# Cross-attention and tree layer: the fp16 halves of x and of the context are transposed by DMAs instead of by TensorE

### Which function is being tuned?

```python
def attention(x_q, ctx, W_Q, b_Q, W_K, b_K, W_V, b_V, W_O, b_O):
    Q = (x_q @ W_Q + b_Q).reshape(B, L, H, dk).transpose(0, 2, 1, 3)
    K = (ctx @ W_K + b_K).reshape(B, S, H, dk).transpose(0, 2, 1, 3)
    V = (ctx @ W_V + b_V).reshape(B, S, H, dk).transpose(0, 2, 1, 3)
    scores = einsum('bhld,bhsd->bhls', Q, K) / sqrt(dk)
    ctx = einsum('bhls,bhsd->bhld', softmax(scores), V)
    return ctx.transpose(0, 2, 1, 3).reshape(B, L, H * dk) @ W_O + b_O

def tree(x, Wq, routers, leaf_values, Wout_w, Wout_b):
    gate = sigmoid((x @ Wq.T) @ routers.T)         # 255 nodes of a binary tree
    leaf_prob = leaf_probs(gate)                   # 256 products along the paths
    return (leaf_prob @ leaf_values) @ Wout_w.T + Wout_b

x = x + attention(layernorm(x), ctx_1024, ...)
x = x + tree(layernorm(x), ...)
```

### What does the change do?

The 16 transposes of a tile on TensorE and the two copies of their results out of PSUM are left out (only the last tile's context is still done so). In their place the sync engine issues two DMA transposes per tile, from SBUF to SBUF, each of 128 x 1024 fp16. The halves of x and of the context, and the transposed context, get two buffers. The projection of a tile runs in groups 2 and 3 of the second tile after it, and Q for the tile two ahead in groups 0 and 1. VectorE's residual comes a tile later, its statistics of x a tile earlier, and its low half of Q in group 3 and no longer in group 0 of the next tile. Loads of x and of weights for later go to ScalarE's queue.

```diff
-        bq_s = xnh[:, 1, 0, :]
-        ones16 = xnh[:, 1, 1, 0:P]
+        bias_room = sb("bias_room", [P, D + P], F16)
+        bq_s = bias_room[:, 0:D]
+        ones16 = bias_room[:, D:D + P]
-        cxh = sb("cxh", [P, 2, D], F16)
-        cxT = v_room[:, 0].rearrange("p a n -> p (a n)")
+        cxh = sb("cxh", [P, 2, 2, D], F16)
+        cxT = [v_room[:, 1 - n].rearrange("p a n -> p (a n)") for n in range(2)]
...
+            def turn_x(i, par):
+
+                wait(sp, xnl_done, i + 1)
+                sp.sem_inc(x_go, 1)
+                sp.dma_start_transpose(xT[:, par].rearrange("p (c t) -> p c t", t=P),
+                                       xnh[:, par].rearrange("p a n -> p (a n)")).then_inc(xT_in[par], 16)
+
+            def turn_ctx(i, par):
+
+                wait(sp, cxl_done, 2 * i + 2)
+                sp.sem_inc(ctx_go, 1)
+                sp.dma_start_transpose(cxT[par].rearrange("p (c t) -> p c t", t=P),
+                                       cxh[:, par].rearrange("p a n -> p (a n)")).then_inc(cxT_in[par], 16)
+
             def stack_queries(t, par):
 
                 wait(sp, ql_done, t + 1)
                 sp.dma_start(q_rows[par], qh[:]).then_inc(q_out, 16)
+                if has(t, 2):
+                    turn_x(t + 2, par)
                 wait(sp, q_out, 16 * t + 16)
                 for at, a in enumerate((0, 1, 0)):
                     sp.dma_start(qs[rows_of(at), par].rearrange("p r g t -> p r (g t)"),
...
+            def moves(i, par):
+                if has(i, 0, -1) and not (isinstance(i, int) and i == NT):
+                    turn_ctx(i - 1, 1 - par)
+                if has(i, 2):
+                    stack_queries(i + 2, par)
+            moves(1, 1)
+            with sp.Fori(1, NT // 2 - 2) as j:
                 for par in range(2):
-                    stack_queries(2 * j + par, par)
+                    moves(2 * j + par, par)
+            for i in range(NT - 4, NT):
+                moves(i, i % 2)
...
-            def x_T(i, par):
...
             def q_chunks(i, par, ms):
                 if ms[0] == 0:
-                    wait(pe, xT_ready, i + 1)
+                    wait(pe, xT_in[par], turned(i, par))
                     wait(pe, ql_done, i)
...
-                    if g == 0 and has(i, -2):
-                        project(i - 2, [2, 3])
-                    if g == 1 and has(i, 3):
-                        x_T(i + 3, 1 - par)
-                    if g == 1 and has(i, 2):
+                    if g == 0 and has(i, 2):
...
                         q_chunks(i + 2, par, [0, 1])
-                    if g == 2:
-                        if has(i, -1):
-                            ctx_T(i - 1, 0)
-                            ctx_T(i - 1, 1)
-                        if has(i, 2):
-                            q_chunks(i + 2, par, [2, 3])
+                    if g == 1 and has(i, 2):
+                        q_chunks(i + 2, par, [2, 3])
...
-                    if g == 3 and has(i, -1):
...
-                        project(i - 1, [0, 1])
...
+                    if g >= 2 and has(i, -2):
+                        if isinstance(i, int) and i == 2:
+                            pe.wait_ge(lo_set[WO_], (2, KC)[g - 2])
+                        project(i - 2, par, [[0, 1], [2, 3]][g - 2])
...
-                    if g == 2 and has(i, 4):
-                        aggregate(i + 4)
+                    if g == 3 and has(i, 5):
+                        aggregate(i + 5)
...
-                    if g == 3 and has(i, 4):
-                        normalise(i + 4)
...
-                    if g == 0 and has(i, 1):
-                        q_low(i + 1)
+                    if g == 3 and has(i, 2):
+                        q_low(i + 2)
...
-                    if g == (0 if isinstance(i, int) and i >= NT - 1 else 2) and has(i, -2) and not (isinstance(i, int) and i > NT):
-                        residual(i - 2)
+                    if g == 0 and has(i, -3) and not (isinstance(i, int) and i >= NT):
+                        residual(i - 3)
                     if g == 1 and has(i, 4):
-                        stats(i + 4)
+                        normalise(i + 4)
+                    if g == 2 and has(i, 5):
+                        stats(i + 5)
...
-            def x_T_out(i, par):
-                wait(act, xT_mm, i + 1)
-                wait(act, q_mm, i - 1)
-                nc.scalar.activation(xT[:, par, :].bitcast(F32), xT_bank.bitcast(F32), ACT.Copy).then_inc(xT_ready, 1)
...
-                    if g == 2 and has(i, 0, -1):
-                        ctx_T_out(i - 1)
```

More of the change, by code:

```diff
@@ L170, in build @@
         k_out, q_out, ks_in = sem("k_out"), sem("q_out"), sem("ks_in")
+        x_go = sem("x_go")
+        xT_in = [sem("xT_in0"), sem("xT_in1")]
+        ctx_go = sem("ctx_go")
+        cxT_in = [sem("cxT_in0"), sem("cxT_in1")]
         qs_in = [sem("qs_in0"), sem("qs_in1")]
@@ L175, in build @@
             "stats_done", "aggr_done", "veps_done", "rstd_done", "xn_done", "xnh_done", "xnl_done", "xb_done"))
-        xT_mm, xT_ready, q_mm, qh_done, ql_done = (sem(n) for n in (
-            "xT_mm", "xT_ready", "q_mm", "qh_done", "ql_done"))
+        q_mm, qh_done, ql_done = (sem(n) for n in ("q_mm", "qh_done", "ql_done"))
         s_mm, max_done, sub_done, exp_done, pT_mm, pTh_done, pTl_done, pv_mm = (sem(n) for n in (
@@ L222, in stacked, with turned @@
             return 16 * STACK // 2 * (t - par) + 16 * STACK
+        def turned(i, par):
+            return 8 * (i - par) + 16
         def max_room(n):
@@ L227, in max_room @@
                     bank[:, 0, GS:GS + 160], bank[:, 7, 0:256])[n]
-        xT_bank = bank[:, 0, :].bitcast(F16)
         q_bank = bank[:, 6, :]
         out_bank = bank[:, 7, :]
-        def ctx_bank(i):
-            return bank[:, 6 if isinstance(i, int) and i == NT - 1 else 5, :].bitcast(F16)
+        last_bank = bank[:, 6, :].bitcast(F16)
         def iterations_a(eng, body, body_b):
@@ L247, in iterations_a @@
                 body(TPB + par, par, 1, par)
-            with eng.Fori(TPB // 2 + 1, NT // 2 - 2) as j:
+            with eng.Fori(TPB // 2 + 1, NT // 2 - 3) as j:
                 for par in range(2):
                     body(2 * j + par, par, 1, 1)
-            for i in range(NT - 4, NT + 1):
+            for i in range(NT - 6, NT + 1):
                 body(i, i % 2, 1, 1)
@@ L321, in _ @@
             sp.wait_ge(lo_set[K_], 1)
+            turn_x(0, 0)
             sp.dma_start(k_rows, khl[:].rearrange("p a c s -> p a (c s)")).then_inc(k_out, 16)
@@ L327, in _, with values_to_columns @@
                              ).then_inc(ks_in, 16)
[L328 to L332, removed]
+            turn_x(1, 1)
+            stack_queries(0, 0)
+            stack_queries(1, 1)
+            def values_to_columns(b):
                 sp.wait_ge(lo_set[V_], b + 1)
@@ L342, in _ @@
                         s0 += n
[L343 to L350, removed]
+            sp.wait_ge(vd_ones, 1)
+            values_to_columns(0)
+            stack_queries(2, 0)
+            values_to_columns(1)
+            sp.wait_ge(vd_in[1], 16 * VD_MOVES)
+            def moves(i, par):
[5 more added lines that the diff above has]
+            with sp.Fori(1, NT // 2 - 2) as j:
                 for par in range(2):
-                    stack_queries(2 * j + par, par)
+                    moves(2 * j + par, par)
+            for i in range(NT - 4, NT):
+                moves(i, i % 2)
             def body(j, par, q):
@@ L427, in scores @@
                 wait(pe, sub_done, n - 1)
-                if isinstance(i, int) and (i, g) == (0, 0):
-                    pe.wait_ge(xT_ready, 3)
-                if g == 2:
-                    wait(pe, xT_ready, min(i + 4, NT) if isinstance(i, int) else i + 4)
                 if isinstance(i, int) and (i, g) == (TPB, 0):
@@ L458, in pv @@
                     wait(pe, cx_done, 2 * i + g // 2 - 1)
-                if g == 2:
-                    wait(pe, cxT_ready, i)
                 for c in range(RC):
@@ L498, in ctx_T @@
                 wait(pe, cxl_done, 2 * i + half + 1)
-                if half == 0:
-                    wait(pe, cx_done, 2 * i + 2)
                 for a in range(2):
@@ L504, in ctx_T, with project @@
                         at = (a * KC + k) * P
-                        mm = nc.tensor.transpose(ctx_bank(i)[:, at:at + P], cxh[:, a, k * P:(k + 1) * P], ident16[:])
+                        mm = nc.tensor.transpose(last_bank[:, at:at + P], cxh[:, 1, a, k * P:(k + 1) * P], ident16[:])
                 if half == 1:
                     mm.then_inc(cxT_mm, 1)
-            def project(i, ks):
+            def project(i, par, ks):
                 if ks[0] == 0:
-                    wait(pe, cxT_ready, i + 1)
+                    if isinstance(i, int) and i == NT - 1:
+                        pe.wait_ge(cxT_ready, 1)
+                    else:
+                        wait(pe, cxT_in[par], turned(i, par))
```

(80 more changed lines are left out.)

7 lines of the change are left out of this document (1 added, 6 removed).

### What did one profiled run look like?

The page is one execution under the profiler, slowest core; times in us unless marked ns, Lnnn a source line. Parts: engine busy times, 40 slices in busy tenths (PEclk is TensorE's granted clock), DMA queues, the critical chain, the costliest instruction groups (busy, mean ns, idle before and its releaser), DMA issues.

```text
span 525.5 us, 15651 instructions
## 1 busy us (share of the span) xinstructions
PE 462.9 (88%) x5490; PEld 364.4 (69%) x5490; DVE 418.9 (80%) x978; ACT 308.8 (59%) x589; POOL 173.2 (33%) x278
## 2 busy tenths in 40 slices
PE   4589499899999999998999999987975888898894
PEld 4268478777888888886887887875544666666661
DVE  0857288788999989898889989878637899998974
ACT  1424386567677676686667667655626567556740
POOL 2342174334435435334444444512110111111100
PEclk9889789999999999999999999999989899999999
DMA  8941476521221221211221221221000012111123
GB/s 266 383 138 60 102 287 237 184 71 50 70 80 50 82 68 50 94 59 52 71 80 50 70 80 50 70 78 56 2 1 0 2 80 81 81 62 59 80 81 120
DMA packets 35264, 47.78 MB, mean 91 GB/s; under 512 B 8397, under 2 KB 24781, under 8 KB 34332
## 3 DMA queue, kind: packets, MB, share of 16 engines
q1 hardware_dynamic: 34936, 47.30, 26.4%
q10 hardware_dynamic: 292, 0.01, 0.0%
HBM read 29.89 MB, written 17.09 MB: 89 GB/s over the span
## 4 chain that ended last, share of the span: by engine, by line
PE 51%; DVE 18%; DMA 13%; issue 7%; ACT 6%; SPq 3%; POOL 1%; DVEq 0%; ACTq 0%
PE bank L492 11%; PE bank L516 10%; PE bank L450 7%; DMA wk_f<-q_rows 5%; DMA q_rows<-qh 5%; PE bank L663 5%; PE bank L633 4%; PE bank L464 4%; DVE wv_f L1008 3%; PE bank L437 2%; SPq L317 2%; DVE st L967 2%; DVE wk_f L982 2%; PE bank L480 2%; PE bank L505 2%
## 5 line engine op out<-in xcount | busy, mean ns | idle before, releaser
L492 PE MATMUL bank<-xT,wq_s 128*128 128x128 f16 x1536 | 102.8, 223 | 0.0
L492 PEld LDWEIGHTS bank<-xT,wq_s 128*128 128x128 f16 x1536 | 94.3, 100 | 0.0
L516 PE MATMUL bank<-wo_s,v_room 128*128 128x512 f16 x384 | 93.2, 379 | 0.7 <-ACT v_room L1101 0.7
L826 DVE TENSOR_REDUCE mx<-bank 128x4 f32<-128x308 f32 x128 | 60.6, 474 | 32.1 <-PE bank L437 29.6
L840 DVE TENSOR_TENSOR pT<-bank,pT 103x384 f16<-103x384 f32 x128 | 69.8, 545 | 16.1 <-ACT pT L1090 15.0
L1084 ACT ACTIVATE pr<-df,dq 128x308 f32<-128x308 f32 x128 | 70.5, 550 | 20.1 <-DVE df L834 19.3
L1090 ACT ACTIVATE pT<-bank 103x384 f16<-103x384 f32 x128 | 62.4, 488 | 33.3 <-PE bank L450 32.2
L450 PE MATMUL bank<-ident,pr 128*103 128x128 f32 x384 | 71.1, 294 | 10.8 <-ACT pr L1084 8.3
L1239 POOL TENSOR_TENSOR xnh<-xn,xnh 128x512 f16<-128x512 f32 x32 | 37.6, 1174 | 108.6 <-ACT xnh L1073 108.6
L1248 POOL TENSOR_TENSOR cxh<-cx,cxh 128x256 f16<-128x256 f32 x64 | 42.9, 670 | 76.4 <-ACT cxh L1096 76.4
L834 DVE TENSOR_TENSOR df<-bank,mx 128x308 f32<-128x308 f32 x128 | 60.3, 471 | 4.4
(11 more groups left out here) (111 smaller groups left out, 784.9 us busy)
## 6 DMA issues: line engine op xcount, KB each, us to landing
wk_f<-q_rows SPq DMA_DIRECT2D x96, 128.0 KB, 2.5
q_rows<-qh SPq DMA_DIRECT2D x32, 256.0 KB, 2.0
out_x<-wk_f SPq DMA_DIRECT2D x15, 512.0 KB, 2.6
xs<-in_x SPq DMA_DIRECT2D x7, 1024.0 KB, 6.8
wk_f<-in_W_K SPq DMA_DIRECT2D x4, 256.0 KB, 4.9
wq_f<-in_W_Q SPq DMA_DIRECT2D x1, 1024.0 KB, 8.6
xs<-in_x SPq DMA_DIRECT2D x2, 512.0 KB, 10.1
wv_f<-in_W_V SPq DMA_DIRECT2D x1, 1024.0 KB, 11.2
```

The source lines that it names most:

```text
L492: mm = nc.tensor.matmul(q_bank[:, m * P:(m + 1) * P], wq_s[:, w, k, m * P:(m + 1) * P], xT[:, par, at:at + P], start=False, stop=(n == 2 a ...
L516: mm = nc.tensor.matmul(out_bank, cxT[:, at:at + P], wo_s[:, w, k, :], start=(k == a == w == 0), stop=(k == KC - 1 and w == 1))
L826: nc.vector.tensor_reduce(mx[:, g % 2, :], s_of(g), AX_X, ALU.max).then_inc(max_done, 1)
```

### How fast was the old version?

| | before |
|---|---|
| median of three runs | 534.01 us |
| the profiled execution | 527.3 us, span 525.5 us |
| TensorE busy (matmuls) | 462.9 us, 88% |
| VectorE busy | 418.9 us, 80% |
| ScalarE busy | 308.8 us, 59% |
| GpSimd busy | 173.2 us, 33% |
| chain that ended last | TensorE 51%, VectorE 18%, DMA 13%, issue 7%, ScalarE 6% |

### Faster or slower?

New time over old: 0.9683, so faster.

The changed kernel took 509.07 us (median of four runs, 507.4 to 512.47) beside 530.71 us before (median of four, 524.93 to 534.66; the 534.01 us above are the median of three of them). The ratio is 0.9683, with a 95% interval of 0.9588 to 0.9778. The profiled execution took 507.4 us, its span is 505.6 us.

The account below looks back on a forecast made before the run. It took TensorE to bound the attention tiles, with VectorE's 9.0 us as the floor after the change. 534 us minus 15 for steady tiles plus 1 for the drain gave 520; it said 519 us, range 503 to 560.

Parts of the forecast that it names:

- TensorE bounds the tile, and loses 0.9 us: Attention part: TensorE is the limit; without two blocks of eight transposes its 9.8 us per tile fall to about 8.9.
- 10.0 us per tile: Attention part before the change: ten copies of Q by ScalarE in 100 us, so a tile takes about 10.0 us.
- VectorE's busy 9.0 us are the floor, and with gaps a tile takes 9.4 to 9.5 us: Attention tiles: VectorE keeps all its work, so its 9.0 us become the floor; with present gaps 9.4 to 9.5 us.
- The term of the sum, 15 us: Attention part: 0.55 us saved in each of some 28 steady tiles, 15 us in all.
- The new place of Q's low half only pays for the DMA transpose in the loop: Q's loop: VectorE's half comes in the same group as ScalarE's, shortening the loop by about 2 us against the added transpose.
- The round trip of 7.0 us: Q's way through DRAM before the change, from write start to last read landed: 7.0 us; the next copy waits for it.
- A transpose that costs the queue up to 2 us fits: Sync queue: no row prices the DMA transpose of 256 KB; at up to 2 us of queue time Q's loop still fits.
- the way to slower: Q's loop: transposes of 4 us or more make it 11.3 us a tile, 573 us total; slower by over 2% had 0.30.
- The drain costs 1 us, the rest stays: End of attention: projection a tile later adds perhaps 1 us to the drain; the second part, the tree layer, stays unchanged.

### Why was the prediction right, and where it was wrong?

**The cause.** The kernel became faster because two things were done together. TensorE was freed of 16 transposes per tile, 0.9 us of a stream that filled the tile of 9.70 us (a tile is 128 tokens); and two chains that close at or just under that length were eased, so that the tile could follow the stream down to 8.72 us. Each half alone gave nothing: the old kernel with 14 of the 16 transposes left out took 529.65 us, the changed kernel with 16 idle transposes put back 526.64 us, against 527.76 us for the kernel before in the same runs; both together took 509.07, where the kernel before took 530.71. The forecast expected the gain from TensorE's saving alone and gave the new order only the part of keeping the queue from doing harm; that the saving came through at all is owed to the order, so its direction is right in part by luck. The loads that moved to ScalarE's queue were not tried by themselves; they are in the 526.64 us too, and bring nothing there.

**The two chains.** The first is Q's way: copy on ScalarE, low half on VectorE, write to DRAM, three reads, and only then the next copy. In the kernel before it takes the whole tile, 9.71 us, of which 3.65 pass from the copy until VectorE comes to the low half, and ScalarE waits 0.90 us for the reads; with 14 transposes left out it still takes 9.51 us. The second is the context's: with the transposes left out, TensorE stood before the one that remained until GpSimd had made the low half of the context, 0.44 us per tile. In the kernel before it has no such wait. With 14 transposes left out and Q's copy waiting for the write alone the old order took 516.55 us; with only the context's transposes moved behind a part of Q 528.05 us; with both 506.69 us, 8.92 us per tile, and TensorE busy without a gap. The change eases the same two: the low half of Q starts 1.90 us after the copy (156.97 to 158.87), and the projection has a tile more of time, so that TensorE waits for nothing between 130 and 200 us. How much each of the two gives within the changed kernel was not measured.

**TensorE bounds the tile, and loses 0.9 us.** Right as to the size: 16 transposes put back into the changed kernel cost 0.89 us per tile. After the change TensorE is busy for 50.00 of 50 us, and taking most of the statistics off VectorE left the tile at 8.72 us. Before the change it was not the only limit: 0.8 us less on TensorE (14 transposes left out) gave 0.13 us per tile, as Q's way closed at the same length. The forecast took 10.0 us per tile from ten copies of Q in 100 us; that stretch holds three long tiles of 10.3 to 11.1 us, and a steady one takes 9.70.

**VectorE's busy 9.0 us are the floor, and with gaps a tile takes 9.4 to 9.5 us.** This is the step that failed. The tile takes 8.72 us with all of VectorE's work in it. VectorE was busy for 49.13 / 50 x 8.72 = 8.57 us of it, and for 45.77 / 50 x 9.70 = 8.88 us in a tile before. One by one its instructions of a tile add up to about 10.0 us in both traces; busy time is their union, and neighbours overlap (one of 0.55 us starts at 156.27, the next at 156.73). Pressed, they overlapped more here, so that the same work filled less time. With TensorE's bias matmuls left out (0.23 us) the tile was 8.66 us and VectorE waited for nothing, the nearest thing to its floor that the runs show. The term of the sum, 15 us, was therefore too small: 24.5 us were gained between the eighth tile's write of Q and the last.

**The new place of Q's low half only pays for the DMA transpose in the loop.** Near in its size, wrong in its weight. It was forecast as a cut of about 2 us that keeps the queue from doing harm; it measured 1.75 us (3.65 to 1.90). But the new places are more than a safeguard: with the DMA transposes and the old places of Q, its low half, the projection and the residual the kernel took 559.6 us, 9.90 us per tile, and ScalarE waited 2 us per tile for the reads. Which of these places matters most was not tried. The round trip of 7.0 us that the forecast read for Q, from write to last read landed, is that of a disturbed tile, whose reads took 4.12 us; in a steady tile the next copy starts 5.35 us after the write. The context's chain was not seen at all.

**A transpose that costs the queue up to 2 us fits.** Right: it held the queue for 1.25 to 1.3 us and landed after 3.1 us, and no steady tile waited for one. The one between Q's write and its reads hardly lengthens the loop, since the queue waits there for the write anyway: 2.28 us from write to first read against 2.03 before. So the way to slower, 4 us each and 573 us in all, didn't come. The Trainium skill (Advanced Engine Details and Errata, section X-Bar Transpose (TRN2)) says that such transposes are as fast as regular DMAs and expects 350 to 400 GB/s; by that, 256 KB would move in about 0.7 us, an estimate from the page. The trace has less: DMA share times tile went from 0.21 x 9.70 = 2.0 us to 0.55 x 8.72 = 4.8 us, so each of the two transposes takes about 1.4 us of all 16 engines, some 190 GB/s, an estimate from these shares. Here the measurement decides.

**The drain costs 1 us, the rest stays.** Nearly: 1.8 us at the end, and 2.8 us in the first eight tiles, which was not forecast. There loads, the reads of Q and transposes meet in the DMA engines: between 60 and 105 us the three reads of Q took 4.6 us to land where they took 2.5 before, and a transpose of x took 6.0 us. TensorE's granted clock was also lower there, 0.74 against 0.92 between 60 and 100 us, while it was busy for 77% of the time against 87%. Which of these lost the 2.8 us, and whether the clock is cause or consequence, wasn't tested.

So 519 us was forecast and 509.07 measured. The sum itself gave 534 - 15 + 1 = 520. Against it the steady gain was larger by 9.5 us, and the losses at both ends by 3.6 us (2.8 and 0.8); the median before turned out at 530.71 and not 534.01 us, which takes off 3.3; that makes 510.8. The last 1.7 us lie between single executions and medians: the two profiled executions differ by 19.9 us, the medians by 21.6.

### What carries over to other kernels?

Before work is taken off the engine that is full, look for the loops that close just under its period, by following one buffer from its write to its next write: here 9.51 us of Q and a wait for the context stood under a tile of 9.70, and 0.8 us less work gave nothing until both were eased. The busy time of a second engine need not be a floor; here it shrank from 8.88 to 8.57 us per tile when the engine was pressed. And where an engine waits for a transfer only to use its source again, it may wait for the transfer that reads this source and not for a later one: that one line brought 13.1 us (529.65 to 516.55) in the old order once TensorE had room. It was not tried in a kernel that does all its transposes, nor in the changed one.

### What did the runs show that had not been expected?

- The old order, with TensorE's wait for GpSimd filled with work and Q's copy waiting for the write alone, took 506.69 us with 2 of 16 transposes and no DMA transpose. It leaves out 14 transposes, so it is no version to be had, but it shows the full gain without them: what the DMA transposes bring is TensorE's time.
- A loop at its limit cost more in the tiles that are disturbed than in the steady ones: between the two kernels of the old order that differ only in what Q's copy waits for, the write or the reads, it is 0.12 us per steady tile and 13.1 us on the whole.
- A DMA transpose from SBUF to SBUF of 128 x 1024 fp16 makes many small packets. The page of the changed kernel counts 74925 under 512 B, against 8397 before; by its 63 transposes that is (74925 - 8397) / 63 = 1056 packets each, of about 250 B. The lines of the sync engine's queue, before and after (packets, MB, share of the 16 engines' span):

```profile
q1 hardware_dynamic: 34936, 47.30, 26.4%
```

```profile
q1 hardware_dynamic: 99544, 55.96, 44.3%
```

The queue's share of the 16 engines rose from 26.4% to 44.3%, though loads of x and of weights went to another queue (7.87 MB, 4.5%), while 17 of the 23 tiles behind the ninth write of Q stayed within 0.1 us of 8.72 us.
